# Three moves in a fused four-layer kernel: where the folded router weight is made, when the cross-attention weights are loaded, and in which order the last stage's results travel

**Profiler page.** One profiled execution on the slowest core, in us unless ns is written; L12 is line 12 of the kernel. 1 busy time (PEld: TensorE's weight loads), 2 busy tenths in 40 slices (PEclk: granted clock), 3 DMA queues, 4 the chain that ended last, 5 costly groups with the idle time before them and its releaser, 6 DMA issues. The chain is left out here.

```text
span 948.6 us, 18472 instructions
## 1 busy us (share of the span) xinstructions
PE 796.0 (84%) x6437; PEld 464.2 (49%) x6443; DVE 704.6 (74%) x1060; ACT 574.4 (61%) x1227; POOL 276.1 (29%) x382
## 2 busy tenths in 40 slices
PE   6999785699999999999987599999916788787774
PEld 6788652122222222222226489999905666634453
DVE  4588555899999999999697423353229899888895
ACT  1433243089999999999982246444404456559894
POOL 8433270000000000000000245565314544544440
PEclk9999987579999999999997699999965799977788
DMA  8000003100101110122225612122143000000011
GB/s 234 17 0 0 1 34 118 64 21 12 37 24 28 38 28 25 28 62 60 74 84 175 222 60 73 67 70 74 45 143 114 1 1 0 1 1 1 23 34 34
DMA packets 39503, 50.46 MB, mean 53 GB/s; under 512 B 8745, under 2 KB 31273, under 8 KB 39297
## 3 DMA queue, kind: packets, MB, share of 16 engines
q1 hardware_dynamic: 35616, 39.15, 13.7%
q0 software_dynamic: 3744, 10.23, 3.3%
q10 hardware_dynamic: 64, 0.07, 0.0%
HBM read 34.67 MB, written 12.46 MB: 50 GB/s over the span
## 5 line engine op out<-in xcount | busy, mean ns | idle before, releaser
L1011 DVE TENSOR_REDUCE att_mh<-banks 128x2 f32<-128x1024 f32 x256 | 295.3, 1218 | 16.9 <-PE banks L892 16.5
L1093 ACT ACTIVATE arena<-banks 128x512 f32<-128x512 f32 x512 | 277.1, 596 | 24.5 <-PE banks L913 16.5
L931 PE MATMUL banks<-arena 128*32 128x256 f32 x2048 | 163.9, 393 | 6.7 <-ACT arena L1065 6.7
L892 PE MATMUL banks<-arena 48*128 48x512 bf16 x512 | 104.7, 406 | 19.2 <-DVE att_mh L1011 12.9
L913 PE MATMUL banks<-arena 51*128 51x512 bf16 x512 | 101.8, 392 | 8.3 <-ACT arena L1093 7.4
L931 PEld LDWEIGHTS banks<-arena 128*32 128x32 f32 x2048 | 41.2, 108 | 111.5 <-issue 55.3
L1021 POOL CAST att_mp<-att_mf 128x16 bf16<-128x16 f32 x16 | 3.1, 196 | 306.4 <-DVE att_mf L980 306.4
L913 PEld LDWEIGHTS banks<-arena 51*128 51x128 bf16 x512 | 25.1, 93 | 116.0 <-ACT arena L1093 108.7
L1417 PE MATMUL banks<-arena 128*128 128x128 f32 x624 | 78.4, 280 | 1.4 <-ACT arena L1474 1.1
L1613 DVE TENSOR_TENSOR arena<-banks,rw_b 128x256 f32<-128x256 f32 x39 | 16.5, 424 | 84.3 <-PE banks L1427 81.6
L1417 PEld LDWEIGHTS banks<-arena 128*128 128x128 f32 x624 | 75.0, 197 | 2.1 <-issue 1.3
(11 more groups left out here) (258 smaller groups left out, 1418.7 us busy)
## 6 DMA issues: line engine op xcount, KB each, us to landing
rw_w<-w_dram SPq DMA_DIRECT2D x8, 512.0 KB, 4.3
arena<-w_dram SPq DMA_DIRECT2D x8, 512.0 KB, 7.2
rw_w<-moe_results SPq DMA_DIRECT2D x8, 512.0 KB, 7.4
qk_parts<-rw_w SPq DMA_DIRECT2D x16, 192.0 KB, 2.4
arena<-qk_parts SPq DMA_DIRECT2D x32, 96.0 KB
X<-x_dram SPq DMA_DIRECT2D x4, 512.0 KB, 7.7
arena<-qk_parts SPq DMA_DIRECT2D x32, 64.0 KB
moe_rows<-arena SPq DMA_DIRECT2D x4, 512.0 KB, 4.6
```

What stands on the lines that cost most here:

```text
L892: mm = pe.matmul(ps_m[:, i % 2, side, :], q[rows, g, c, (s % 2) * 512 + t * P:(s % 2) * 512 + (t + 1) * P], k[rows, g, c, half * 512:(half ...
L931: mm = pe.matmul(ps_o[32 * j:32 * (j + 1), at], v[:, s // 2 % SLOTS, w, j, :], e[:, u % E_SLOTS, j, at], start=w == part == 0, stop=w == U ...
L1011: dve.tensor_reduce(mh[:, s % 2, half, :, c, t], ps_m[:, i % 2, :, :], AX.X, ALU.max).then_inc(item_read, 1)
L1093: act.activation(e[:, u % E_SLOTS, j, :], ps_s[:, n % BANKS, :], ACT.Exp).then_inc(step_read, 1)
```

**Starting point.**

| what | value |
|---|---|
| median of 3 runs | 951.3 us (948.58 to 952.37) |
| the profiled execution's own time | 950.38 us |
| its span in the profile | 948.6 us |
| mean granted TensorE clock | 0.904 of full speed |
| TensorE matmul busy | 796.0 us (84%) |
| VectorE busy | 704.6 us (74%) |
| ScalarE busy | 574.4 us (61%) |
| GpSimd busy | 276.1 us (29%) |
| row maxima, VectorE L1011, 256 times | 295.3 us |
| exponentials, ScalarE L1093, 512 times | 277.1 us |

**Task.**

```python
x = x + xattn0(layernorm(x), ctx_768, ...)
# second layer, hs = layernorm(x)
Q, K, V = hs @ q_w + q_b, hs @ k_w + k_b, hs @ v_w + v_b         # 16 heads, 8 dimensions each
attn = softmax(Q @ K.T / sqrt(8))
ao = attn @ V                                                    # 128 columns
mla_out = concat([ao, zeros]) @ o_w + o_b
probs = softmax(mla_out @ router_w + router_b)                   # 8 experts
topw, topi = top_k(probs, 2)
topw = topw / (topw.sum(-1) + 1e-08)
h1 = gelu(mla_out @ w1[e] + b1[e]); h2 = h1 @ w2[e] + b2[e]
x = x + hs + 0.3 * sum(topw * h2)
x = x + xattn1(layernorm(x), ctx_768, ...)
x = x + ffn1(layernorm(x), ...)
```

**Modification.**

- `D.products` is split into `D.turn` (two transposes) and `D.products` (eight small matmuls). They stand at items 4 and 8 of the first maxima, where before they stood after item 23, just ahead of the first scores. ScalarE's and VectorE's copies and GpSimd's broadcast move with them.
- The cross-attention's keys are loaded in the load turn 0 (stage 12) in place of turn 2, its queries and output weights in turn 1 in place of turn 3 (stage 15).
- In the last stage each of the two queues sends its denominators first and its numerators after; the division waits for the denominators, inverts, and then waits for the numerators.
- Four linked operations on the experts' weights stand behind the last address of the gathers, where before they stood ahead of the counts.

```diff
+    def move_last(self, eng, o, heads):
+        eng.wait_ge(self.sums_out, STAGES)
         for j in heads:
...
+            self.move_sums(eng, o, STAGES - 1, j, self.last_sums)
+        for j in heads:
+            self.move_rows(eng, o, STAGES - 1, j, self.last_rows)
 
     def divide(self, dve, b, stages, rows, at):
 
-        for n in range(SLOTS):
+        last = stages == STAGES
+        if last:
+            dve.wait_ge(self.last_sums, 16 * GROUP)
+        for n in range(0 if last else SLOTS):
             dve.wait_ge(self.moved[n], 16 * self.moves * len(range(n, stages, SLOTS)))
         num, den = self.num[rows, b * SEQ + at.start:b * SEQ + at.stop], self.den[b][rows, at]
         dve.reciprocal(den, den).then_inc(self.inverted, 1)
         self.inversions += 1
+        if last:
+            dve.wait_ge(self.last_rows, 16 * GROUP)
         dve.wait_ge(self.inverted, self.inversions)
         dve.tensor_tensor(num, num, den, ALU.mult).then_inc(self.divided, 1)
...
         for i in range(ITEMS + BEFORE_TURN):
+            if i == 4:
+                D.turn(pe, ps_o, ident)
+            if i == 8:
+                D.products(pe, ps_o)
             maximum(i)
         pe.wait_ge(T.v_placed, CHUNKS)
         turn(0)
         for i in range(ITEMS + BEFORE_TURN, ITEMS + AHEAD):
             maximum(i)
-        D.products(pe, ps_o, ident)
...
-            if i == ITEMS + AHEAD + 1:
+            if i == ITEMS - 1:
                 D.take_bias(dve, ps_o)
...
         dve.wait_ge(both_chosen, CHOICES)
-        linked(dve.tensor_tensor(big[:, :], best[:, 0, :], best[:, 1, :], ALU.add))
...
         dve.tensor_scalar(gather_at[:, :], second[:, :], 0.0, None, ALU.max).then_inc(at_known, 1)
+
+        linked(dve.tensor_tensor(big[:, :], best[:, 0, :], best[:, 1, :], ALU.add))
...
             R.load(sp, turn, a["w1"])
-            if turn == 2:
+            if turn == 0:
                 C.load_keys(sp, a["ctxT"], a["Wk1"], a["Wv1"], a["bk1"], a["bv1"], a["mask8"])
-            if turn == 3:
+            if turn == 1:
                 C.load_queries(sp, a["Wq1"], a["Wo1"], a["bq1"], a["bo1"])
```

More of the change, by code:

```diff
@@ L749, in __init__, with move_rows, move_sums, move @@
         self.sums_out, self.inverted, self.inversions = m.sem("sums_out"), m.sem("inverted"), 0
+        self.last_sums, self.last_rows = m.sem("last_sums"), m.sem("last_rows")
         self.moves = 2 * GROUP
-    def move(self, eng, o, s, heads=range(GROUP)):
+    def move_rows(self, eng, o, s, j, moved):
         g, at = s // 2, (s % 2) * 512
+        row = GROWS * (g % GROUP) + j * HD
+        eng.dma_start(self.num[row:row + HD, g // GROUP * SEQ + at:g // GROUP * SEQ + at + 512], o[32 * j:32 * j + HD, s % SLOTS, :]
+                      ).then_inc(moved, 16)
+    def move_sums(self, eng, o, s, j, moved):
+        g, at = s // 2, (s % 2) * 512
+        row = GROWS * (g % GROUP) + j * HD
+        eng.dma_start(self.den[g // GROUP][row:row + HD, at:at + 512], o[32 * j + HD:32 * j + 2 * HD, s % SLOTS, :]
+                      ).then_inc(moved, 16)
+    def move(self, eng, o, s):
         if s == 0:
@@ L759, in move @@
         eng.wait_ge(self.sums_out, s + 1)
-        for j in heads:
[L761 to L765, removed]
+        for j in range(GROUP):
+            self.move_rows(eng, o, s, j, self.moved[s % SLOTS])
+            self.move_sums(eng, o, s, j, self.moved[s % SLOTS])
+    def move_last(self, eng, o, heads):
+        eng.wait_ge(self.sums_out, STAGES)
+        for j in heads:
+            self.move_sums(eng, o, STAGES - 1, j, self.last_sums)
+        for j in heads:
+            self.move_rows(eng, o, STAGES - 1, j, self.last_rows)
     def divide(self, dve, b, stages, rows, at):
-        for n in range(SLOTS):
+        last = stages == STAGES
+        if last:
+            dve.wait_ge(self.last_sums, 16 * GROUP)
+        for n in range(0 if last else SLOTS):
             dve.wait_ge(self.moved[n], 16 * self.moves * len(range(n, stages, SLOTS)))
@@ L786, in __init__, with turn @@
                                                                          m.sem("made"), m.sem("owr_in"))
-    def products(self, pe, bank, ident):
+    def turn(self, pe, bank, ident):
         pe.wait_ge(self.R.w_in, 16 * self.R.loads)
@@ L793, in products @@
         mm.then_inc(self.turned, 1)
+    def products(self, pe, bank):
         pe.wait_ge(self.spread, 1)
@@ L877, in sync @@
         A.move(sp, o, STAGES - 2)
-        A.move(sp, o, STAGES - 1, range(GROUP // 2))
+        A.move_last(sp, o, range(GROUP // 2))
     def tensor(pe):
@@ L1039, in gpsimd @@
         T.inverse_roots(pool, 3)
+        pool.wait_ge(D.R.w_in, 16 * D.R.loads)
+        pool.tensor_copy(D.obb[:, :, :], D.R.ob[:, :].unsqueeze(2).to_broadcast([P, KD, P])).then_inc(D.spread, 1)
         pool.wait_ge(W.w_in, 16 * W.loads)
@@ L1044, in gpsimd @@
         pool.tensor_copy(identb[:, :], ident[:, :]).then_inc(identb_in, 1)
-        pool.wait_ge(D.R.w_in, 16 * D.R.loads)
-        pool.tensor_copy(D.obb[:, :, :], D.R.ob[:, :].unsqueeze(2).to_broadcast([P, KD, P])).then_inc(D.spread, 1)
         values(0)
@@ L1082, in scalar @@
         T.mid_parts(act, 3)
+        D.take_turned(act, ps_o)
         turned(0)
-        D.take_turned(act, ps_o)
         act.wait_ge(T.split_lo, 2 * CHUNKS)
@@ L1098, in scalar @@
         out(STAGES - 1)
-        A.move(act, o, STAGES - 1, range(GROUP // 2, GROUP))
+        A.move_last(act, o, range(GROUP // 2, GROUP))
     return Programs(sync, tensor, vector, gpsimd, scalar)
@@ L1596, in vector @@
         dve.tensor_scalar(gather_at[:, :], second[:, :], 0.0, None, ALU.max).then_inc(at_known, 1)
+        linked(dve.tensor_tensor(big[:, :], best[:, 0, :], best[:, 1, :], ALU.add))
+        linked(dve.scalar_tensor_tensor(out=big[:, :], in0=total[:, :], scalar=1e-8, in1=big[:, :], op0=ALU.mult, op1=ALU.add))
+        linked(dve.reciprocal(big[:, :], big[:, :]))
+        linked(dve.scalar_tensor_tensor(out=weight[:, :, :], in0=best[:, :, :], scalar=0.3,
+                                        in1=big[:, :].unsqueeze(1).to_broadcast([P, CHOICES, TILES]), op0=ALU.mult, op1=ALU.mult))
         def stage_weights(t):
```

**Predicted.** The prediction took four short stretches to lie on the path, each shifting everything behind it. Gains of 1.0 + 1.1 + 1.5 + 0.15 = 3.8 us took 951.3 to 947.5 us, range 944.0 to 950.5 us.

**Outcome.** The kernel needs nearly the same time, 0.41% less.

The changed kernel takes 946.57 us (median of 18 runs, 944.16 to 949.55) against 950.93 us of the kernel before (18 runs, 947.16 to 954.32). The medians differ by 4.4 us. The ratio, an estimate from the runs of both and not quite the quotient of the medians, is 0.9959 with a 95% interval of 0.9945 to 0.9972: faster by 0.41%, or 3.9 us (2.7 to 5.2 us). The profiled execution took 946.91 us, with a span of 945.1 us and a mean granted clock of 0.905.

What follows compares the result with a forecast made beforehand.

Steps and rivals of the forecast that it cites:

- The first scores: Ahead of the first scores: with the fold moved into the maxima they wait for the maxima's DMA; gain 1.0 us.
- The cross weights: Keys' products in the last stage: loading two stages earlier removes the 1.13 us bias-load wait; last sums 1.1 us sooner.
- The order of the last transfers: Last divisions: half the issues no longer precede the inversion, numerators land under its 1.75 us; own gain 1.5 us.
- The experts' weights: Ahead of the experts' counts: moving four operations behind the addresses, into the first gather's time, gives some 0.15 us.
- The opposite case: First stage: fold holds up maxima more than it frees, clock rises later; 956 us; slower by over 0.5% given 0.04.

**Why the prediction was right, and which step missed.**

The forecast was 947.5 us, 3.8 us under before, within 944.0 to 950.5 us; 946.57 us was measured, 4.4 us under the 950.93 us of the kernel before in the same comparison, and 3.9 us by the ratio.

The main cause of the measured outcome is three short stretches on the path, each cut by a little over a microsecond. From the first product for a maximum to the first scores the kernel takes 29.26 us in place of 30.54 (1.28 us less). From stage 15's turn, TensorE's transposition of that stage's maxima, to the exponentials behind the keys' products it takes 19.81 in place of 20.98 (1.17 us). From the last copy of the sums to the last-stage inversion it takes 4.31 in place of 5.61 (1.30 us, 0.1 us of which goes back to a wait for the numerators). That is about 3.6 us, inside the 2.7 to 5.2 us measured. Each part made alone shortened its own stretch by the same amount (1.26, 1.17 and 1.32 us) and left the other two within 0.1 us. The three ratios alone, 0.9991, 0.9984 and 0.9980, add up to 0.45% against the 0.41% of the whole, though none of the three is clear of no change by itself. So the traces show the cause, and the times agree with it. A further gain behind the first scores, where the granted clock rises sooner, is told below.

- The first scores were forecast to gain 1.0 us: 2.0 us freed by taking the fold from ahead of them, less 1.0 us for its products and bias copy held against VectorE's maxima. It was 1.28 us. The hold-up was 0.95 us at the bf16 maxima's turn, as forecast. The DMA that then decides landed 1.1 us after its issue ended, where 1.4 us had been taken from another transfer; this is what made the gain larger. With the products made fourfold at the old place, the first scores came 5.1 us later and stage 15 4.5 us later, so this place does count nearly one to one.
- The cross weights were forecast to gain the 1.13 us of idle time ahead of the keys' products. It was 1.17 us, and with the loads alone moved it reached the last inversion in full (1.23 us), because VectorE idled 2.96 us there before. The size was partly luck: with the loads at the old place that idle time was 0.72 to 1.16 us in four traces, by when the last load landed. Up to 0.3 us may go back in stage 14: from its turn to stage 15's it took 19.21 to 19.32 us with the loads moved and 19.05 to 19.10 us in those four.
- The order of the last transfers was forecast to give 1.5 us of its own, with the two gains adding up under those 2.96 us. They did add: together the inversion came 2.46 us sooner against stage 15's turn, and VectorE's idle time was 0.50 us. The size was a little too large, 1.3 us: the issues took 1.46 us less, but the denominators' release came 1.56 us after the last issue in place of 1.40 us, and the numerators came 0.1 us after the end of the inversion.
- The experts' weights were forecast to give some 0.15 us. This step missed: they gave nothing that shows. The forecast set VectorE's start on the counts against the end of TensorE's matmul in a single execution, in which the two happened to lie 0.3 us apart. In the changed kernel VectorE idles 1.60 us at that place, with the weights' move alone 1.20 us, and with everything but that move it still idles 0.40 us. With the fold, the loads or the transfers' order changed alone, and the four operations at their old place, it idles 1.11, 0.67 and 0.54 us. The counts' matmul waits for transposes ahead of it in TensorE's order, and came 5.72 to 6.96 us after the first logit operation in seven traces (before, changed and five variants that make the fold once). Only in the trace that the forecast was read from, with 5.72 us, did VectorE start later than the matmul allowed (0.55 us after its start, against 0.37 to 0.38 us in the six others), and there the 0.15 us were real. From 6.13 us on, the four VectorE operations of 0.94 us ahead of the counts are free.
- The opposite case, the fold holding up the maxima for more than it frees and the clock rising later, did not come: 0.95 us held against 2.2 us freed, and the clock rose sooner. A pair of scores takes 0.61 us at the low clock and 0.39 us at the full one. The first pair under 0.5 us starts 38.3 to 39.9 us behind the first maximum in the three traces with the fold moved, and 41.5 to 43.1 us behind it in the four with the fold at its old place and size.

That last point is a gain that the forecast did not count. From the first maximum to stage 1's turn the three traces with the fold moved took 45.06 to 45.46 us, the four others 47.13 to 47.57 us. The means differ by 2.1 us, of which 1.3 us are there at the first scores and 0.8 us come behind them, still in stage 0. Why the clock rises sooner is not shown. That the total of 3.8 us came so close to the 3.9 us measured is therefore in part luck: this gain was not in the sum, and the 0.15 us of the experts' weights and 0.2 us of the last transfers did not come. The stages behind stage 0 are alike, 18.91 to 18.93 us from turn to turn up to stage 14's, but for one of 19.2 us in every version.

What stays open is what surrounds these stretches. In the two traces compared, the distance from the first maximum to the experts' counts fell by 3.2 us only, as the way from the logits to the counts was 0.6 us longer in the changed kernel. Behind the counts, 431.8 us before and 430.2 us after, the kernel before had the longest of the eight traces (the others 428.9 to 430.2 us), so that difference is not put down to the change. The traced execution of the changed kernel also began the second layer 2.05 us later than the one of the kernel before, and the cause lies ahead of every changed instruction. The changed kernel and the version with everything but the weights' move began the second layer at 119.7 and 119.6 us, the six others at 117.6 to 117.8 us. In those two traces TensorE had idled 3.38 and 3.06 us ahead of its instruction at 24 us, and the granted clock, in slices of 2 us, was 0.50 to 0.71 from 24 to 28 us; in the six others it had idled 1.95 to 2.78 us and the clock stayed at 1.00. How often this happens in the timed runs of either kernel is not known, and it is as large as half of the change.

**What to carry to other kernels.**

A stage whose slices show TensorE, VectorE and ScalarE at nine tenths can still lose a microsecond at each of its seams: read them one by one, for the last thing that stands ahead of the next engine's work, and move only that. Two gains ahead of one wait add up as long as their sum stays under the idle time in front of it. Taking operations out of an engine's way helps only if the event behind them is there already; the idle time at that place should be looked at in more than one execution, since it can be that of another engine's order. A part worth a tenth or two of a per cent was not clear of noise in the time of this kernel, but it showed in the distance between two instructions that both versions have. How far such a distance can be trusted has to be seen from versions that leave it alone: the one to the first scores repeated within 0.02 us, the one behind the keys' loads varied by 0.4 us and the one from logits to counts by 1.1 us.

**What the runs showed of the hardware.**

In one trace a short wait of TensorE came with a cost larger than itself. In the kernel before, TensorE idled 1.13 us ahead of the keys' products and the granted clock stayed at 1.00, or 2.4 GHz. With the products fourfold, the same load landed 5.5 us after its issue ended in place of 4.3 us, TensorE idled 2.30 us, and the granted clock was 0.50, or 1.2 GHz, from 496 to 504 us; the products at 495.01 us already ran slow. The stretch to the next exponentials took 3.8 us more for 1.2 us more of waiting. At the start of the program the granted clock also fell in the two traces in which TensorE had idled 3.06 and 3.38 us, and stayed at 1.00 in the six in which it had idled 1.95 to 2.78 us, so the length of the idle time alone does not tell whether the clock falls: 2.30 us went with a fall in stage 15 and 2.78 us without one here. The Trainium skill, in "TensorE: Matmul & The Clock Gate", section "What's actually happening", says that a gate ahead of the array passes fewer clock pulses depending on how busy it has been of late; this run agrees, with 2.30 us of idle time ahead of the fall. Moving the loads forward takes away that wait, and so this exposure too. Whether it ever struck the timed runs of the kernel before was not tried.

The landing of a transfer counts beside its issue. The maxima's DMA landed 1.1 us after its last issue ended, the last stage's transfers 1.3 to 1.4 us after it in the old order and 1.5 to 1.6 us in the new one, and the bias load from memory 3.9 to 5.5 us after it. The Trainium skill, in "DMA: Bandwidth & Descriptors", section "Anatomy of one DMA — SWDGE (gpsimd) path", says of transfers that GpSimd issues that their fixed cost is dominated by completion and not by setup; the transfers here are issued by SyncE and ScalarE, so no run here tests that. For these the 1.1 to 1.6 us between the last issue and the release are longer than one issue of 0.62 to 0.75 us (ScalarE's first took 1.46 us). The gain of the reordered transfers came from having fewer issues ahead, at about 0.7 us each, and not from faster landings.
